# One convolution tap on TensorE instead of two, logarithms in the shared PSUM banks, carries saved by transfers

## The chip, the core and the metric

One core of a Trainium2 chip runs the whole program. The metric is the device time of one execution in microseconds (us). Five engines matter: TensorE (PE in the profile; PEld is its weight load), VectorE (DVE), ScalarE (ACT), GpSimd (POOL) and SyncE (SP), which here only issues transfers. Each runs its own instruction list in order and waits on semaphores that the others raise.

## What is computed

A state-space (Mamba) layer on 2 x 2048 tokens of 256 channels, followed by a mixture of eight experts. The part that the change touches, cut from the reference (L = 2048, DI = 512, DS = 16, DC = 4 taps):

```python
xz = jnp.einsum('bld,pd->blp', xn, in_proj_w)
xi, z = (xz[..., :DI], xz[..., DI:])
xc = lax.conv_general_dilated(jnp.swapaxes(xi, 1, 2), conv_w, (1,), [(DC - 1, 0)], feature_group_count=DI, ...)
xc = jax.nn.silu(jnp.swapaxes(xc + conv_b[None, :, None], 1, 2))
delta = jax.nn.softplus(xp[..., :1] * dt_w[:, 0] + dt_b)
dA = jnp.exp(delta[..., None] * A)
dB = delta[..., None] * Bp[:, :, None, :] * x[..., None]
def step(h, inp):
    dA_t, dB_t, C_t = inp
    h = dA_t * h + dB_t
    return (h, jnp.einsum('bdn,bn->bd', h, C_t))
```

After it come the gate with silu(z), the output projection, two layer norms, the router (top 2 of 8) and the experts.

## The kernel before

**Tiling.** The 4096 tokens are cut into eight sections of 512 (`SEC`). The 512 inner channels are four groups of 128 (`DG`), there are 16 states (`NST`), so a section has 64 steps (`STEPS`): step k handles state n = k // 4 and group g = k % 4. VectorE makes the recurrence over 512 tokens in one scan instruction (`scan`, L1438), which reads the decay that ScalarE made (`exp_decay`, L780, six steps ahead) and the input u that TensorE transposed into a PSUM bank (`make_u`, L1094) from uT, which ScalarE makes, every second state's last quarter GpSimd (`make_uT`, L797 and L620). GpSimd multiplies the states of two steps with C (`make_ch`, L632), and TensorE adds them up in y (`add_y`, L1105), six steps behind (`LAG`).

**A plan orders the rest.** In a section c the four engines also do other sections' work: the front of section f = c + 1 (projection xi, convolution, silu, x_proj, softplus, z, dxT), the back of b = c - 1 (gate, out, residual, x1) and the routing of r = c - 2. `PLAN` (L54) and `LAST_PLAN` (L69) name for each kind of piece the steps at which it is put; every engine walks c and k and issues what is due behind that step's own instructions. A number in `PLAN` is so a place in each engine's own list, not a time. Section 0 has no b and r, section 7 no f.

**Shared banks.** Six PSUM banks hold y and u. All other products of TensorE go through two shared banks in turn, as units in the order of `unit_order` (L89): unit N uses bank N % 2; TensorE raises `filled` with each, waits in `open_bank` until the unit before in that bank is emptied, and the reader raises `emptied` (L415 to L426).

**Convolution.** For f > 0 TensorE makes `PT` = 2 of the four taps, per group, tap and half a matmul of 128 x 256 with a diagonal weight (`convolve`, L1152); VectorE adds tap 2 in the bank (`add_near_tap`, L1452) and tap 3 while it takes the result to SBUF (`add_tap`, L1459). Then ScalarE makes silu of it (`silu_xc`, L861) and of z (L866) between two table loads, at step 26.

**Softplus.** x_proj gives a row dt, which ScalarE takes out (`take_xp`), and which SP stores and loads again into 128 partitions (`spread_dt`, L469; in SP's list ahead of a load of C, `load_c`, L457). ScalarE makes per group the input (L889), its absolute value (L894), exp (L900) and log (L903) in the tile `soft`, which lies on `xi`; VectorE makes delta = max(input, 0) + log (`make_delta`, L1471, both inputs in SBUF); GpSimd makes dx = delta * xc (`make_dx`, L607); TensorE transposes it (`dx_T`, L1193), and ScalarE takes it (`take_dxT`, L907) as the next section's dxT.

**Carry.** At the end of each state's four scans ScalarE copies the last column of four h buffers to `carry` (`save_carry`, L805), which the same state's scans of the next section start from; sections 3 and 7 end a batch row and save nothing. `h` is a ring of `RH` = 8 steps, `ch` a ring of `RC` = 6 pairs, and a scan waits until the copy of two states before is done.

Of the kernel before, what the change touches and what calls it, by code (L numbers as in the profile page):

```python
# [9 lines left out]
ALU = mybir.AluOpType  # L10
# [6 lines left out]
DG = DI // P  # L17
KD = DIM // P
NST = 16
TAPS = 4  # L20
HALO = TAPS - 1
PT = TAPS - 2
# [21 lines left out]
RH = 8  # L44
RC = 6
# [23 lines left out]
LAST_PLAN = {  # L69
    "skip": [6, 6, 7, 7], "x1T": [0, 6], "ygT": [12, 12, 13, 15], "rt": [17], "cnt": [20],  # L70
    "out": [18, 18, 21, 21, 21, 22, 22, 22, 24, 24, 25, 26, 26, 26, 30, 30], "x1T_b": [49, 49], "rt_b": [50],
    "cnt_b": [58], "take_x1T": [6, 6], "take_ygT": [13, 15, 15, 20], "gate_exps": [19], "silu": [26], "rstd2": [33],
    "x1": [45, 45, 46, 47], "take_x1T_b": [48, 48], "gate_exps_b": [52], "gate": [5, 5, 5, 6],
    "choose": [18, 18, 18, 19], "place": [21, 21], "residual": [22, 23, 27, 31], "choose_b": [51, 52, 52, 54],
    "place_b": [59, 59], "gate_inputs": [15], "gates": [21], "dispatch": [22, 22, 26, 26, 32, 36, 37, 38],
    "shift2": [34], "gate_inputs_b": [51], "gates_b": [59], "dispatch_b": [61, 62, 63],
# [12 lines left out]
def unit_order():  # L89
# [70 lines left out]
def build(nc, x, norm_w, norm_b, in_w, conv_w, conv_b, xp_w, dt_w, dt_b, a_log, d_skip, out_w,  # L160
          router_w, router_b, w1, b1, w2, b2, out):
    with ExitStack() as ctx:
# [187 lines left out]
        carry_done = sem("carry_done")  # L350
# [71 lines left out]
        def wait_filled(eng, *name):  # L422
            eng.wait_ge(filled, UNIT[name] + 1)
# [19 lines left out]
        def _(sp):  # L443
# [26 lines left out]

            def load_x(s):
# [33 lines left out]
            for c in range(NSEC):  # L505
# [51 lines left out]
        def _(pool):  # L557
# [46 lines left out]
            def make_dx(f, g):  # L604
                pool.wait_ge(delta_done, DG * f + g + 1)
# [1206 lines left out]
```

## Time and profile before

| | |
|---|---|
| median of three runs | 1293.32 us (1293.3 to 1296.0) |
| the profiled execution, its own time | 1296.53 us |
| its span, from the first to the last instruction | 1294.8 us |
| TensorE's granted clock, mean | 0.962 of full speed |
| scans, first to last | 49.5 to 948.6 us |
| experts and the rest | 948.6 to 1294.8 us |

The profile is of one execution. A row of a window gives its length and the busy time of each engine in it; a row of a timeline gives start, length (from the first start to the last end where several are merged, x2), engine, line, what is written from what, and in brackets how long the engine was idle before it and what released it. Instructions overlap a little at their ends, so distances of starts say what one costs in a row.

### The profile page before, as it was taken

What the parts mean: (1) busy time and instruction counts of PE and PEld (TensorE: products, weight loads), DVE (VectorE), ACT (ScalarE), POOL (GpSimd) and SP (SyncE); (2) the same over time, 40 slices, a digit from 0 to 9 for tenths busy, and PEclk for the clock granted to TensorE, in tenths of its full rate; (3) what the DMA queues carried; (4) which work ended last, traced back from release to release, by engine and by line L of the source; (5) the groups of instructions that cost most, each with busy time, mean ns of one, the idle gap of its engine ahead of it and who ended that gap; (6) DMA issues with size and microseconds to landing.
All of it is one profiled execution on the core that took longest, in us unless ns stands there. A gap on an engine that the chain in (4) does not pass through costs nothing.

```text
span 1294.8 us, 20372 instructions
## 1 busy us (share of the span) xinstructions
PE 1173.3 (91%) x7486; PEld 1008.2 (78%) x7486; DVE 874.7 (68%) x1252; ACT 936.8 (72%) x1599; POOL 865.1 (67%) x561
## 2 busy tenths in 40 slices
PE   8898898899979889997998999898879999999995
PEld 6777797788769778976987897788668777777774
DVE  4697888879888988987898888898861111111125
ACT  4899999999899989989898988998921111111115
POOL 1497877877897798889779978998953221211245
PEclk9998999899989999999999999898989999999998
DMA  3144120121212122111211201133302322333345
GB/s 87 51 125 131 40 76 33 43 88 44 65 43 91 41 67 82 50 51 43 82 39 67 69 33 37 48 115 111 111 25 82 69 54 85 94 102 102 93 123 199
DMA packets 62082, 96.89 MB, mean 75 GB/s; under 512 B 9591, under 2 KB 47628, under 8 KB 61854
## 3 DMA queue, kind: packets, MB, share of 16 engines
q1 hardware_dynamic: 51406, 79.13, 18.7%
q0 software_dynamic: 10032, 15.13, 5.2%
q8 instruction: 60, 0.98, 0.3%
q10 hardware_dynamic: 544, 1.31, 0.3%
q14 instruction: 40, 0.33, 0.1%
HBM read 73.47 MB, written 27.65 MB: 78 GB/s over the span
## 4 chain that ended last, share of the span: by engine, by line
PE 59%; ACT 19%; DVE 8%; POOL 7%; issue 5%; DMA 2%; POOLq 0%; DVEq 0%; ACTq 0%; SPq 0%
PE banks L1423 11%; PE banks L1412 11%; PE banks L1094 10%; PE banks L1105 8%; DVE h L1438 6%; ACT decay L780 6%; ACT uT L797 5%; PE banks L1138 5%; POOL ch L632 3%; PE banks L1208 3%; PE banks L1152 2%; PE banks L1117 2%; PE banks L1162 2%; POOL slot_rows L661 2%; PE banks L1184 2%
## 5 line engine op out<-in xcount | busy, mean ns | idle before, releaser
L632 POOL TENSOR_TENSOR ch<-h,c_bc 128x1024 f32<-128x1024 f32 x255 | 601.8, 2374 | 111.2 <-DVE h L1438 95.6
L1438 DVE TENSOR_TENSOR_SCAN h<-decay,carry,banks 128x512 f32<-128x512 f32 x384 | 474.3, 1265 | 73.0 <-PE banks L1094 47.8
L1094 PE MATMUL banks<-ident,uT 128*128 128x128 f32 x2048 | 330.4, 286 | 75.2 <-DVE h L1438 31.0
L780 ACT ACTIVATE decay<-delta,nega 128x512 f32<-128x512 f32 x512 | 359.6, 713 | 31.2 <-DVE h L1438 28.8
L1094 PEld LDWEIGHTS banks<-ident,uT 128*128 128x128 f32 x2048 | 249.3, 146 | 137.2 <-DVE h L1438 68.0
L1105 PE MATMUL banks<-ident,ch 128*128 128x128 f32 x2048 | 315.3, 281 | 1.7 <-POOL ch L632 1.6
L1105 PEld LDWEIGHTS banks<-ident,ch 128*128 128x128 f32 x2048 | 250.6, 146 | 2.4 <-POOL ch L632 2.4
L1066 ACT ACTIVATE hid<-banks,b_sb 128x640 f32<-128x640 f32 x64 | 50.8, 794 | 221.0 <-PE banks L1412 221.0
L726 POOL DMA_INDIRECT y_rows<-eo_w,gidx x35 | 54.3, 1550 | 202.2 <-DVE eo_w L1730 196.9
L1438 DVE TENSOR_TENSOR_SCAN h<-decay,banks 128x512 f32<-128x512 f32 x128 | 150.7, 1208 | 35.7 <-PE banks L1094 31.1
L797 ACT ACTIVATE uT<-dxT_odd,bcT 128x512 f32<-128x512 f32 x232 | 158.5, 710 | 0.0
L797 ACT ACTIVATE uT<-dxT_even,bcT 128x512 f32<-128x512 f32 x220 | 150.2, 711 | 0.2 <-PE banks L1094 0.2
L1719 DVE TENSOR_TENSOR eo<-banks,b_bc 128x256 f32<-128x256 f32 x40 | 17.0, 424 | 98.4 <-PE banks L1423 98.3
L661 POOL DMA_INDIRECT slot_rows<-rows,slot x64 | 65.4, 1023 | 20.1 <-issue 12.0
L1423 PE MATMUL banks<-w_odd,hid 128*128 128x256 f32 x320 | 70.1, 380 | 1.9 <-ACT hid L1066 1.9
L1423 PE MATMUL banks<-w_even,hid 128*128 128x256 f32 x320 | 70.1, 380 | 1.4 <-ACT hid L1066 1.4
L1412 PE MATMUL banks<-xgT,w_even 128*128 128x320 f32 x256 | 70.3, 433 | 0.9 <-ACT xgT L1057 0.9
L1412 PE MATMUL banks<-xgT,w_odd 128*128 128x320 f32 x256 | 70.1, 432 | 0.0
L1423 PEld LDWEIGHTS banks<-w_odd,hid 128*128 128x128 f32 x320 | 60.5, 190 | 11.2 <-ACT hid L1066 3.1
L1423 PEld LDWEIGHTS banks<-w_even,hid 128*128 128x128 f32 x320 | 60.5, 190 | 10.4 <-ACT hid L1066 2.3
L1709 DVE COPY xgT<-banks 128x640 f32<-128x640 f32 x15 | 12.4, 824 | 81.7 <-PE banks L1398 81.5
L1184 PE MATMUL banks<-in_sb,xnT 128*128 128x256 f32 x256 | 66.6, 388 | 0.0
(183 smaller groups left out, 1528.4 us busy)
## 6 DMA issues: line engine op xcount, KB each, us to landing
c_bc<-c_rows SPq DMA_DIRECT2D x64, 512.0 KB, 3.7
w_even<-in_w_dram SPq DMA_DIRECT2D x8, 1024.0 KB, 6.9
w_odd<-in_w_dram SPq DMA_DIRECT2D x8, 1024.0 KB, 7.5
slot_rows<-rows POOLq DMA_DIRECT2D x1, 5160.0 KB, 25.9
xg<-slot_rows SPq DMA_DIRECT2D x7, 645.0 KB, 4.3
x_in<-in_x_dram SPq DMA_DIRECT2D x8, 512.0 KB, 6.4
xb<-in_x_dram SPq DMA_DIRECT2D x8, 512.0 KB, 7.3
y_rows<-rows SPq DMA_DIRECT2D x8, 512.0 KB, 6.4
```

Source lines behind the costliest of these rows:

```text
L632: pool.tensor_tensor(ch[:, j % RC, :, :], h[:, k % RH:k % RH + 2, :], c_bc[:, q % RB, n % 2:n % 2 + 1, :].to_broadcast([P, 2, SEC]), ALU.m ...
L661: pool.indirect_dma_start(slot_rows[:, :], bass.IndirectOffsetOnAxis(ap=slot[:, i, k:k + 1], axis=0), rows[:, i, k, :], None, bounds_check ...
L726: pool.indirect_dma_start(y_rows[:, :], bass.IndirectOffsetOnAxis(ap=gidx[:, e % 2, t:t + 1], axis=0), eo_w[:, e % 2, t, :], None, bounds_ ...
L780: act.activation(decay[:, k % RD, :], delta[:, c % 2, g, :], ACT.Exp, scale=nega[:, n % NST, g:g + 1]).then_inc(decay_done, 1)
L797: act.activation(uT[:, n % 2, i, :], source, ACT.Copy, scale=bcT[:, c % 2, i, 1 + n % NST:2 + n % NST]).then_inc(uT_act, 1)
L1094: mm = pe.transpose(u_ps[k % 2][:, tcol(i)], uT[:, n % 2, i, g * P:(g + 1) * P], ident[:, :])
L1105: mm = pe.matmul(y_ps[i][:, g * P:(g + 1) * P], ch[:, j % RC, k % 2, tcol(i)], ident[:, :], is_transpose=True, start=False, stop=(k % STEP ...
L1138: mm = pe.matmul(bank[:, half_of(h)], in_sb[:, k, g * P:(g + 1) * P], xnT[:, k, half_of(h)], start=(piece == 0), stop=(k == KD - 1), skip_ ...
L1184: mm = pe.matmul(bank[:, half_of(h)], xnT[:, k, tcol(i)], in_sb[:, k, DI + h * HALF_SEC:DI + (h + 1) * HALF_SEC], start=(piece == 0), stop ...
L1412: mm = pe.matmul(banks[:, 2 * (m % 2) + a, 0:HALF], w1_sb[e % 2][:, kd, m * P:(m + 1) * P], xgT[:, e % 2, kd, a * HALF:(a + 1) * HALF], st ...
L1423: mm = pe.matmul(banks[:, 4 + (ST * e + t) % 2, 0:DIM], hid[:, m, t * P:(t + 1) * P], w2_sb[e % 2][:, m, :], start=(m == 0), stop=(m == HG ...
L1438: dve.tensor_tensor_scan(h[:, k % RH, :], decay[:, k % RD, :], u_ps[k % 2], start, ALU.mult, ALU.add).then_inc(scans, 1)
```

## The change

TensorE keeps one tap (`PT` = 1) for f > 0, and VectorE adds `NEAR` = 2 near taps in the bank and then the last. The logarithm of the softplus is written to a shared bank, as a unit "ln" of the order that TensorE doesn't fill; VectorE makes delta from there, and its end marks the bank empty, which ScalarE, GpSimd and TensorE wait for. SP saves the carries by transfers, with four semaphores in turn; the rings become `RH` = 12 steps and `RC` = 4 pairs, so that a scan waits for the transfer of three states before. The plan is made anew.

```diff
-PT = TAPS - 2
+PT = 1
+NEAR = HALO - PT
...
-RH = 8
-RC = 6
+RH = 12
+RC = 4
+RK = 4
...
-    "ygT": [10, 11, 12, 13], "conv": [13, 14, 15, 15, 17, 17, 19, 19, 20, 20, 21, 22, 23, 23, 23, 25], "rt": [26],
+    "ygT": [10, 11, 12, 13], "conv": [14, 15, 17, 19, 20, 22, 23, 25], "rt": [25],
...
-    "z": [44, 45, 45, 45, 46, 46, 48, 48, 48, 48, 49, 50, 53, 54, 54, 54], "dxT": [56, 57, 58, 58], "xnT": [61, 62],
+    "z": [43, 43, 44, 44, 44, 44, 45, 45, 51, 51, 51, 51, 52, 52, 53, 53], "dxT": [55, 57, 58, 58], "xnT": [60, 61],
...
-    "abs": [46, 47, 47, 48], "soft": [47, 47, 47, 50], "take_xpT": [43], "rstd2": [39], "x1": [54, 54, 58, 58],
+    "abs": [45, 47, 47, 47], "soft": [46, 47, 48, 49], "take_xpT": [43], "rstd2": [42], "x1": [55, 57, 57, 58],
...
-    "tap": [18, 18, 20, 20, 24, 24, 26, 26], "choose": [27, 28, 28, 29], "place": [33, 33],
-    "residual": [29, 31, 34, 36], "delta": [51, 51, 52, 53], "take_z": [47, 51, 53, 55], "shift1": [17],
-    "gate_inputs": [29], "gates": [34], "dispatch": [34, 36, 36, 40, 40, 43, 50, 50], "dx": [49, 50, 50, 52],
-    "shift2": [50], "input": [46, 48, 48, 48],
+    "tap": [16, 16, 18, 20, 20, 21, 24, 24, 24, 25, 25, 26], "choose": [28, 28, 28, 29], "place": [33, 34],
+    "residual": [31, 31, 34, 36], "delta": [49, 49, 50, 50], "take_z": [44, 45, 52, 54], "shift1": [15],
+    "gate_inputs": [29], "gates": [34], "dispatch": [34, 36, 36, 40, 40, 42, 50, 50], "dx": [47, 49, 50, 50],
+    "shift2": [42], "input": [45, 45, 46, 46],
...
+                for j in due(c, k, "soft"):
+                    order += [("ln", f, j - 1)] if j else []
+                    order += [("ln", f, j)] if j == DG - 1 else []
...
+            def save_carry(n):
+
+                if is_saved(n):
+                    sp.wait_ge(scans, DG * (n + 1))
+                    first = DG * n % RH
+                    with nc.allow_non_contiguous_dma(reason="one number per scan"):
+                        sp.dma_start(carry[:, n % NST, :], h[:, first:first + DG, SEC - 1]).then_inc(carry_done[n % RK], 16)
...
+                    save_carry(NST * c + 2 * j)
+                    save_carry(NST * c + 2 * j + 1)
                     if 8 * c + RB + j < ALL // 8:
                         load_c(8 * c + RB + j)
...
             def make_dx(f, g):
-                pool.wait_ge(delta_done, DG * f + g + 1)
+                if f:
+                    wait_emptied(pool, "ln", f, g)
+                else:
+                    pool.wait_ge(delta_done, g + 1)
...
-                    act.activation(soft[:, g, 0:SEC], soft[:, g, 0:SEC], ACT.Ln, bias=1.0).then_inc(soft_ln, 1)
+                    result = soft[:, g, 0:SEC]
+                    if f:
+                        least(act, emptied_by("ln", f, g), UNIT["ln", f, g] // 2)
+                        result = bank_of("ln", f, g)
+                    act.activation(result, soft[:, g, 0:SEC], ACT.Ln, bias=1.0).then_inc(soft_ln, 1)
...
-                    if n and k % DG == 2:
-                        save_carry(n - 1)
...
-                if g == 0 and n >= 2:
-                    least(dve, carry_done, SAVED[n - 2])
+                if g == 0 and n >= RH // DG:
+                    least(dve, carry_done[(n - RH // DG) % RK], 16 * SAVED[n - RH // DG])
...
-            def add_near_tap(f, g):
-
+            def add_near_tap(f, g, m):
+
+                j = PT + m
                 wait_filled(dve, "conv", f, g)
-                dve.scalar_tensor_tensor(out=bank_of("conv", f, g), in0=xi[:, g, PT:PT + SEC],
-                                         scalar=cw_sb[:, g, PT:PT + 1], in1=bank_of("conv", f, g),
+                least(dve, near_tap, NEAR * (DG * (f - 1) + g) + m if m else 0)
+                dve.scalar_tensor_tensor(out=bank_of("conv", f, g), in0=xi[:, g, j:j + SEC],
+                                         scalar=cw_sb[:, g, j:j + 1], in1=bank_of("conv", f, g),
                                          op0=ALU.mult, op1=ALU.add).then_inc(near_tap, 1)
...
-                                         in1=soft[:, g, 0:SEC], op0=ALU.max, op1=ALU.add).then_inc(delta_done, 1)
+                                         in1=bank_of("ln", f, g), op0=ALU.max, op1=ALU.add)\
+                    .then_inc(emptied_by("ln", f, g), 1)
```

`LAST_PLAN` is made anew too: its silu goes from step 26 to 20, its gate inputs from 15 to 17, and its x1, routing and dispatch move by up to three steps.

## Rows read from the trace of the kernel before

**Rows 1.** The page, part 1: busy us (share of the span) xinstructions.

```profile
PE 1173.3 (91%) x7486; PEld 1008.2 (78%) x7486; DVE 874.7 (68%) x1252; ACT 936.8 (72%) x1599; POOL 865.1 (67%) x561
```

**Rows 2.** Sections 2 and 3 as windows: length, PE PEld DVE ACT POOL busy, clock, DMA.

```profile
271.60:387.60 116.00, 105.13 (x764) 92.70 (x763) 101.21 (x130) 107.71 (x191) 97.98 (x61) 0.97 0.19 62
387.60:503.10 115.50, 105.42 (x765) 93.21 (x763) 101.73 (x128) 107.33 (x177) 98.52 (x61) 0.97 0.19 61
```

**Rows 3.** VectorE's timeline in section 3, steps 17 to 20: start, length, engine, line, work.

```profile
417.72 2.45 DVE L1438 TENSOR_TENSOR_SCAN h<-decay,carry,banks 128x512 f32<-128x512 f32 x2 [0.25 <-PE banks L1094]
420.09 0.73 DVE L1452 SCALAR_TENSOR_TENSOR banks<-xi,cw_sb,banks 128x512 f32<-128x512 f32 x1
420.94 0.75 DVE L1459 SCALAR_TENSOR_TENSOR xc<-xi,cw_sb,banks 128x512 f32<-128x512 f32 x1
421.60 2.45 DVE L1438 TENSOR_TENSOR_SCAN h<-decay,carry,banks 128x512 f32<-128x512 f32 x2
```

**Rows 4.** Timelines of TensorE, ScalarE and again TensorE in section 3, steps 20 to 32.

```profile
422.93 0.66 PE L1094 MATMUL banks<-ident,uT 128*128 128x128 f32 x4 [0.52 <-DVE h L1438]
...
435.64 0.72 ACT L861 ACTIVATE xc<-xc,cb_sb 128x512 f32<-128x512 f32 x1 [0.16 <-DVE xc L1459]
...
444.60 0.63 PE L1094 MATMUL banks<-ident,uT 128*128 128x128 f32 x4 [1.82 <-DVE h L1438]
```

**Rows 5.** Windows of section 3, steps 47 to 52: columns as in rows 2.

```profile
471.70:482.10 10.40, 6.69 (x44) 5.96 (x43) 8.72 (x8) 10.40 (x18) 9.60 (x6) 0.86 0.20 62
482.10:491.40 9.30, 8.35 (x49) 7.51 (x49) 9.30 (x9) 8.82 (x15) 8.89 (x8) 0.79 0.05 17
```

**Rows 6.** TensorE's timeline in section 3, steps 51 to 59.

```profile
480.80 1.08 PE L1094 MATMUL banks<-ident,uT 128*128 128x128 f32 x4 [3.71 <-ACT uT L797]
...
482.53 1.06 PE L1094 MATMUL banks<-ident,uT 128*128 128x128 f32 x4
...
496.62 1.14 PE L1193 MATMUL banks<-ident,xi 128*128 128x128 f32 x8 [1.66 <-ACT dxT_even L907]
```

**Rows 7.** Timelines of VectorE (scans 52 and 60) and ScalarE (x1) in section 3.

```profile
481.98 1.28 DVE L1438 TENSOR_TENSOR_SCAN h<-decay,carry,banks 128x512 f32<-128x512 f32 x1 [0.66 <-ACT decay L780]
...
488.25 1.52 ACT L831 ACTIVATE rows<-xb,shift,rstd 128x512 f32<-128x512 f32 x2 [0.48 <-POOL shift L602]
...
498.29 4.79 DVE L1438 TENSOR_TENSOR_SCAN h<-decay,carry,banks 128x512 f32<-128x512 f32 x4 [2.27 <-ACT decay L780]
```

**Rows 8.** Groups by line, shapes apart: xcount | busy us, mean ns | idle before.

```profile
L1152 PE MATMUL banks<-xi,conv_diag 128*128 128x256 f32 x248 | 65.6, 381 | 0.0
...
L1471 DVE SCALAR_TENSOR_TENSOR delta<-delta,xi 128x512 f32<-128x512 f32 x28 | 38.2, 1382 | 0.0
...
L1459 DVE SCALAR_TENSOR_TENSOR xc<-xi,cw_sb,banks 128x512 f32<-128x512 f32 x30 | 22.4, 747 | 5.8 <-PE banks L1152 2.8
...
L1452 DVE SCALAR_TENSOR_TENSOR banks<-xi,cw_sb,banks 128x512 f32<-128x512 f32 x28 | 20.4, 730 | 0.0
...
L805 ACT ACTIVATE carry<-h 128x4 f32<-128x4 f32 x96 | 18.7, 195 | 0.0
```

**Rows 9.** First softplus input to first dxT copy, sections 3 and 1: all; L1471 alone.

```profile
468.70:496.00 27.30, 21.53 (x139) 19.05 (x137) 24.83 (x22) 26.82 (x45) 25.90 (x17) 0.87 0.09 29
236.30:263.30 27.00, 20.76 (x139) 19.17 (x137) 20.90 (x22) 27.00 (x48) 21.79 (x15) 0.87 0.06 23
...
468.70:496.00 27.30, 6.68 (x4) 0.87 0.09 29
236.30:263.30 27.00, 2.74 (x4) 0.87 0.06 23
```

**Rows 10.** Transfers: dt and dtb loads (KB, us to landing), landing of L457.

```profile
xi<-dt_rows SPq DMA_DIRECT2D x7, 256.0 KB, 3.4
...
dtb_sb<-in_dt_b_dram SPq DMA_DIRECT2D x1, 2.0 KB, 2.4
...
DMA to landing us min/median/max: 3.3/3.7/8.3
```

More of the change, by code:

```diff
@@ L68 @@
+    "gate_inputs": [29], "gates": [34], "dispatch": [34, 36, 36, 40, 40, 42, 50, 50], "dx": [47, 49, 50, 50],
+    "shift2": [42], "input": [45, 45, 46, 46],
 }
 LAST_PLAN = {
[L70 to L73, printed above, removed]
+    "skip": [6, 6, 7, 7], "x1T": [0, 6], "ygT": [12, 12, 14, 16], "rt": [17], "cnt": [19],
@@ L74 @@
+    "out": [18, 18, 21, 21, 21, 22, 22, 22, 24, 24, 25, 26, 26, 26, 30, 30], "x1T_b": [46, 48], "rt_b": [50],
+    "cnt_b": [58], "take_x1T": [11, 11], "take_ygT": [13, 15, 15, 20], "gate_exps": [19], "silu": [20], "rstd2": [32],
+    "x1": [44, 45, 46, 47], "take_x1T_b": [49, 49], "gate_exps_b": [61], "gate": [5, 5, 5, 6],
     "choose": [18, 18, 18, 19], "place": [21, 21], "residual": [22, 23, 27, 31], "choose_b": [51, 52, 52, 54],
-    "place_b": [59, 59], "gate_inputs": [15], "gates": [21], "dispatch": [22, 22, 26, 26, 32, 36, 37, 38],
@@ L76 @@
-    "shift2": [34], "gate_inputs_b": [51], "gates_b": [59], "dispatch_b": [61, 62, 63],
+    "place_b": [59, 59], "gate_inputs": [17], "gates": [19], "dispatch": [22, 22, 26, 26, 29, 33, 34, 35],
+    "shift2": [36], "gate_inputs_b": [53], "gates_b": [59], "dispatch_b": [60, 61, 62],
 }
@@ L140, with fills, is_saved @@
 UNIT = {name: n for n, name in enumerate(ORDER)}
+def fills(name):
+    return sum(1 for other in ORDER[:UNIT[name] + 1] if other[0] != "ln")
+def is_saved(n):
+    return (n // NST) % PERB != PERB - 1
 def saved(n):
-    return sum(1 for m in range(n + 1) if (m // NST) % PERB != PERB - 1)
+    return sum(1 for m in range(n % RK, n + 1, RK) if is_saved(m))
 SAVED = [saved(n) for n in range(NSEC * NST)]
@@ L349, in build @@
         scans = sem("scans")
-        carry_done = sem("carry_done")
+        carry_done = [sem(f"carry_done_{s}") for s in range(RK)]
         ch_done = sem("ch_done")
@@ L422, in wait_filled @@
         def wait_filled(eng, *name):
-            eng.wait_ge(filled, UNIT[name] + 1)
+            eng.wait_ge(filled, fills(name))
         def wait_emptied(eng, *name):
@@ L776, in exp_decay @@
                 c, n, g = k // STEPS, k // DG, k % DG
-                if k % STEPS < DG:
-                    act.wait_ge(delta_done, DG * c + g + 1)
+                if k % STEPS < DG and c:
+                    wait_emptied(act, "ln", c, g)
+                if k < DG:
+                    act.wait_ge(delta_done, g + 1)
                 least(act, scans, k - RD + 1)
@@ L798, in make_uT @@
                                scale=bcT[:, c % 2, i, 1 + n % NST:2 + n % NST]).then_inc(uT_act, 1)
-            def save_carry(n):
-                if (n // NST) % PERB != PERB - 1:
-                    act.wait_ge(scans, DG * (n + 1))
-                    first = DG * n % RH
-                    act.activation(carry[:, n % NST, :], h[:, first:first + DG, SEC - 1], ACT.Copy)\
-                        .then_inc(carry_done, 1)
             def front_rstd(s):
@@ L1457, in add_tap @@
                 wait_filled(dve, "conv", f, g)
-                least(dve, near_tap, DG * (f - 1) + g + 1 if f else 0)
+                least(dve, near_tap, NEAR * (DG * (f - 1) + g + 1) if f else 0)
                 dve.scalar_tensor_tensor(out=xc[:, g, :], in0=xi[:, g, HALO:], scalar=cw_sb[:, g, HALO:TAPS],
@@ L1645, in _ @@
                         for j in due(c, k, "tap"):
[L1646 removed]
+                            if j % (NEAR + 1) < NEAR:
+                                add_near_tap(f, j // (NEAR + 1), j % (NEAR + 1))
+                            else:
+                                add_tap(f, j // (NEAR + 1))
                     if b >= 0:
```

13 lines of the change are left out of this document (6 added, 7 removed).

## The prediction

> **What bounds the kernel now.** I read the page first: TensorE is busy 91% of the span, the other engines 67 to 72%, which makes a change that takes matmuls away look good [rows 1]. A share of the whole span says nothing about a place, so I cut the scan phase into its sections (a section is 512 tokens, 64 scan steps) and asked for the busy time in each. Sections 2 and 3 last 116.0 and 115.5 us, and no engine fills one: in section 3 TensorE is busy 105.4, ScalarE 107.3, VectorE 101.7, GpSimd 98.5 us [rows 2]. So the limit changes within a section, and the order of the work decides. Two stretches matter here.
>
> The convolution stretch, steps 16 to 26. In VectorE's timeline scans and taps stand back to back; the one wait is 0.25 us [rows 3]. TensorE waits for VectorE there (0.52 us at 422.93) [rows 4]. The last tap then frees ScalarE's silu, which had waited 0.16 us for it, and ScalarE's run of silus, table load, decays and uT ends where TensorE makes the input of scan 32 (TensorE idle 1.82 us, to 444.60) [rows 4]. So the end of the fourth group's taps carries the section on.
>
> The softplus stretch, steps 46 to 60. ScalarE is busy in practically all of it: 10.40 of 10.40 and 8.82 of 9.30 us in its first half [rows 5]. It ends where TensorE waits 1.66 us for ScalarE to empty a bank of dxT [rows 6], and scan 60 after that by 2.27 us [rows 7].
>
> **TensorE makes one tap, not two.** Per later section 8 of 16 matmuls go, 56 in seven sections; a matmul is two records here, so 112 records at 65.6/248 = 0.265 us: 29.6 us of TensorE's time, 4.2 a section [rows 8]. All of it lies at steps 13 to 25, where VectorE is the late one; what can be had on the path is the 0.25 us wait [rows 3]. I take -0.25 us a section; the other end, all 4.2 us, is a rival below.
>
> **VectorE adds one tap more per group.** Four instructions a section. Nearest row: the near tap, 0.73 us [rows 8]. By the timeline a near tap and the dependent tap start 0.85 us apart, and that tap and the next scan 0.66 us [rows 3], so 4 x 0.66 = 2.6 to 4 x 0.85 = 3.4 us; I take 2.85, since of the four added ones some stand before another tap and some before a scan. With the -0.25: **+2.6 us a section**, and nothing hides it: VectorE has no gap there, and all that follows (silu, x_proj, dt, softplus) hangs on the fourth group. Times seven sections that convolve for a next one: **+18.2 us**.
>
> **Logarithms to the shared banks.** The softplus result then comes to VectorE from PSUM, not SBUF. Nearest row for the new form (one input in each) is the tap, 747 ns; now the line takes 1382 in the mean [rows 8], and the four of section 3 take 6.68 us together [rows 9], for 3.0 in the new form: VectorE gains 3.7 us. The rule for such waits is in the Trainium skill, "SBUF — State Buffer", section "Who interferes with whom": a VectorE instruction with two SBUF inputs contends with GpSimd reads, one with a single SBUF input doesn't. The trace agrees (6.68 us where GpSimd is full of products and dispatch, 2.74 in section 1 without dispatch), and credited in full that gain would take 3.7 us from the sum for each section like the third.
>
> I credit none of it, because the trace has the trial in it. In section 1 there is no dispatch on GpSimd, and the same four took 2.74 us [rows 9]. From the first softplus input to the first dxT copy that section took 27.0 us, section 3 27.3, with VectorE busy 20.90 against 24.83 us, and ScalarE busy 27.00 and 26.82 [rows 9]. ScalarE's program sets this stretch.
>
> What happens to ScalarE's program? The same 4 inputs, 4 absolutes, 4 exponentials, 4 logarithms; the plan starts the inputs one step earlier, at step 45, ahead of a uT that stood outside the stretch, and it loses a 0.48 us wait for GpSimd's shift [rows 7] (moved to step 42). The inputs can't start earlier, though: the dt row lands 3.4 us after its issue [rows 10], and that is where the first one starts now. Three new waits come in. A logarithm waits until the bank's last user is done, and logarithms 2 and 3 until delta 0 and 1 are added; behind it stand decays and uT, for which TensorE waits. Delta 1 waits at step 49 for logarithm 1, which stands in ScalarE's list behind all inputs, all absolutes and three exponentials; behind that delta stand scans 50 and 51. And dx on GpSimd is put at step 47, ahead of the delta it needs; behind it stands the product for steps 48 and 49, which TensorE wants only six steps later. Against that, deltas and dx are through earlier. Bounds: -0.5 us (the 0.48 us wait) to +2.3 us (the 2.27 us at scan 60 once more) [rows 7]. I take **+0.5**, nearer the low end, since ScalarE's sum hardly changes: 7 x 0.5 = **+3.5 us**, from -4 to +16.
>
> **Last columns by transfers.** ScalarE loses 96 copies of 195 ns [rows 8], 16 in a section, 3.1 us at most. Sections 3 and 7 save none already, and section 3 is 115.5 us where section 2, with 16 copies, is 116.0 [rows 2]: so the price lies between 0 and -0.5 us. I take -0.1, as ScalarE waits for scans elsewhere in the section: six times, **-0.6 us**. SP's queue gets 96 transfers, two a turn ahead of a c_bc load, which waits longer anyway, for GpSimd's product. Such a transfer is 512 elements of 4 bytes; the nearest row, a load of 512 elements into 128 partitions, landed in 2.4 us, and the slowest c_bc load in 8.3 [rows 10]. A scan needs it eight steps later (ring of 12), at least 8 x 2.45 / 2 = 9.8 us [rows 3]. So no wait, from 0 to +1 us a section if it goes late. Fewer buffers for ch (4 pairs, not 6) cost nothing while TensorE trails by three pairs.
>
> **Last section.** Its plan is shifted, not its work; I take 0, and as an estimate of its bound one wait of this kind, 1.66 us [rows 6], either way. The expert phase after it is untouched.
>
> **Sum.** +18.2 + 3.5 - 0.6 = +21 us. The profiled execution took 1296.5 us (span 1294.8), 3.2 over the median of 1293.3; it becomes 1317.6, and the median **1314.4 us**.
>
> **Rivals.** (1) Faster: the softplus stretch gives more than the taps take. Section 3 has 0.66 + 2.27 us of VectorE waiting before scans 52 and 60 [rows 7] and 3.7 us of slow deltas [rows 9]: 6.6 us. It decides where over 2.6 of these come back. All of it would be -4.0 x 7 = -28 us, 1265; half, 1288. For it: deltas and dx come earlier. Against: section 1 against 3 [rows 9]. 8%.
> (2) TensorE bounds throughout, and its 29.6 us come back: 1264 us. For it: 91% busy [rows 1]; against: TensorE waits for VectorE in the very stretch [rows 4]. 3%. The Trainium skill's "Perfetto Trace Analysis", section "Identifying the Most-Contended Engine", says to optimise the engine of highest occupancy first, by weight loads where it is TensorE; the section rows speak against that here.
> (3) VectorE's total decides: +28 x 0.73 and -(38.2 - 28 x 0.747) = +20.4 - 17.3 = +3 us, 1296 us. For it: VectorE's row is full in the taps [rows 3]. Against: section 1 [rows 9]. 6%.
> (4) Slower still: TensorE idles more, and its clock falls. It ran at 1.2 GHz after its 3.71 us idle at 480.80, granted 0.79 in that stretch [rows 5, 6], and a step (u and y) then took 1.73 us (480.80 to 482.53) [rows 6] against some 1.2 of a scan [rows 3]. Four such steps more in each section, in the taps or after the new wait of delta: 4 x 0.5 x 7 = +14 us: 1328 us. Point of decision: an idle time of TensorE of some 3 us where there was none. 15%.
> That the transfers are late and each scan group waits is the change not doing what it says: within (4)'s size.
>
> **Chances.** Forecast 68%, rivals 8, 3, 6, 15. The range leaves out (1), (2), half of (3) and the worst of (4): 1297 to 1336. Anything within 0.2% (2.6 us) of before can't be told from no change. Faster: 8 + 3 = 11%. Same: 5%, most of (3). Slower: 84%.
>
> **What would show it.** Right: VectorE's row in steps 16 to 26 has twelve taps back to back and lasts 2.6 us more, and ScalarE stays full from the first input to the first dxT copy in about 27 us. Logarithm readers take about 0.74 us. No scan waits for a transfer. Wrong: the taps' stretch grows by less than 2 us, that run from input to dxT copy is clearly under 27 us, or new idle time of TensorE stands before scans with a clock below 1.

## The result and the profile after

The changed kernel takes 1318.68 us (1317.32 to 1321.18) against 1293.5 for the kernel before in the same comparison: ratio 1.0192, 95% interval 1.0173 to 1.0212. Its profiled span is 1315.6 us, 20.8 more than before; the profile of before is of one of its slower executions (1296.5 us) and that of after of its fastest (1317.3), so the spans differ by 4 us less than the medians, which are 25.2 us apart.

Part 1 of the page after (busy us, share of the span, instructions), with the line of all transfers:

```profile
PE 1157.7 (88%) x7374; PEld 981.4 (75%) x7374; DVE 876.5 (67%) x1280; ACT 927.7 (71%) x1503; POOL 860.7 (65%) x561
...
DMA packets 112769, 97.07 MB, mean 74 GB/s; under 512 B 60279, under 2 KB 98316, under 8 KB 112542
```

TensorE and ScalarE lose 15.6 and 9.1 us of work, VectorE has only 1.8 us more [rows 1], and the kernel is 25 us slower. So it wasn't the amount of work that decided. Sections 2 and 3 as windows, and the run from the first softplus input to the first dxT copy of section 3 (columns as in rows 2):

```profile
277.19:398.07 120.88, 105.57 (x750) 92.19 (x747) 100.80 (x133) 107.42 (x177) 98.26 (x61) 0.94 0.23 60
398.07:517.37 119.30, 102.30 (x745) 88.96 (x746) 100.67 (x133) 106.73 (x176) 97.92 (x60) 0.97 0.19 59
481.64:510.23 28.59, 19.57 (x134) 17.18 (x132) 21.71 (x22) 28.18 (x45) 26.07 (x18) 0.88 0.08 28
```

Sections 2 and 3 grow by 4.9 and 3.8 us [rows 2]; the run grows from 27.30 to 28.59 us, although VectorE has 3.1 us less to do in it [rows 9]. The groups of the changed lines (columns as in rows 8):

```profile
L1176 PE MATMUL banks<-xi,conv_diag 128*128 128x256 f32 x136 | 39.3, 384 | 3.2 <-ACT ygT L938 3.2
...
L1478 DVE SCALAR_TENSOR_TENSOR banks<-xi,cw_sb,banks 128x512 f32<-128x512 f32 x56 | 41.5, 742 | 3.0
L1485 DVE SCALAR_TENSOR_TENSOR xc<-xi,cw_sb,banks 128x512 f32<-128x512 f32 x30 | 21.9, 729 | 3.5 <-PE banks L1176 2.8
L1497 DVE SCALAR_TENSOR_TENSOR delta<-delta,banks 128x512 f32<-128x512 f32 x28 | 18.6, 685 | 32.3 <-ACT banks L929 32.3
...
L929 ACT ACTIVATE banks<-xi 128x512 f32<-128x512 f32 x28 | 15.8, 578 | 0.0
```

112 matmul records are gone (248 to 136), as counted. Delta takes 685 ns instead of 1382 [rows 8], but VectorE now stands 32.3 us ahead of it, waiting for the logarithms: the shorter work turned into a wait. VectorE's timeline in section 3, steps 17 to 20, where two added near taps stand in a row and scans follow without a gap:

```profile
427.26 1.60 DVE L1478 SCALAR_TENSOR_TENSOR banks<-xi,cw_sb,banks 128x512 f32<-128x512 f32 x2
428.77 2.45 DVE L1462 TENSOR_TENSOR_SCAN h<-decay,carry,banks 128x512 f32<-128x512 f32 x2
431.14 0.72 DVE L1485 SCALAR_TENSOR_TENSOR xc<-xi,cw_sb,banks 128x512 f32<-128x512 f32 x1
```

Where the 20.8 us went, by the starts of the scans in VectorE's timelines, summed over sections 0 to 6 (after less before): steps 0 to 16 -1.7; **the taps, 16 to 27, +17.0**; 27 to 41 -3.9; **the softplus stretch, 41 to 60, +14.7**; 60 to 64 -0.5. Then section 7 -2.4, what follows the last scan -2.2, ahead of the first -0.3.

Section 3 in detail, in us from its first scan (387.59 before, 398.07 after), all from the timelines; c_bc is the load of C, the row is the dt row, and the last column is the last experiment, e12:

| event | before | after | e12 |
|---|---|---|---|
| scan 16 | 28.63 | 28.03 | 28.03 |
| scan 27 | 47.93 | 49.80 | 49.80 |
| ScalarE copies the dt row out of its bank | 72.48 | 75.17 | 75.17 |
| scan 41 | 74.32 | 75.83 | 75.82 |
| SP issues the c_bc load | 74.62 | 77.10 | 77.37 |
| SP issues the row's store | 75.00 | 77.47 | 75.78 |
| SP issues the row's load | 77.64 | 80.12 | 76.93 |
| first softplus input | 81.09 | 83.57 | 81.39 |
| first dxT copy | 108.41 | 112.16 | 110.91 |
| scan 60 | 110.70 | 114.46 | 113.21 |

Scan 41 comes 1.5 us later, the first softplus input 2.5. Between them lies one chain. The queues of SP and then GpSimd's and ScalarE's timelines after, in the same time:

```profile
475.17 0.32 SPq L472 DMA_DIRECT2D c_bc<-c_rows  x1
475.54 0.29 SPq L481 DMA_DIRECT2D dt_rows<-bt  x1
475.88 0.33 SPq L477 DMA_DIRECT2D c_rows<-bt  x1
478.19 0.34 SPq L484 DMA_DIRECT2D xi<-dt_rows  x1
```

```profile
470.44 4.70 POOL L660 TENSOR_TENSOR ch<-h,c_bc 128x1024 f32<-128x1024 f32 x2
475.10 1.04 POOL L648 TENSOR_TENSOR uT<-dxT_odd,bcT 128x512 f32<-128x512 f32 x1
```

```profile
473.24 0.59 ACT L894 ACTIVATE bt<-banks 33x512 f32<-33x512 f32 x1 [0.18 <-PE banks L1186]
...
478.85 0.71 ACT L827 ACTIVATE uT<-dxT_odd,bcT 128x512 f32<-128x512 f32 x1
481.64 1.52 ACT L911 ACTIVATE delta<-xi,dtb_sb,dtw_sb 128x512 f32<-128x512 f32 x2 [2.08 <-DMA xi<-dt_rows]
```

The row is out of its bank at 473.83, yet its store leaves at 475.54: in SP's list it stands behind a load of c_bc, and that load leaves 0.03 us after GpSimd's second product ends (470.44 + 4.70). The row then lands, and ScalarE, whose list holds nothing else ahead of the inputs, stands idle for 2.08 us. The waits of the whole kernel after (us in total, times, longest):

```profile
DVE h L1462 <- PE banks L1118: 44.6, 52, 3.3
...
DVE delta L1497 <- ACT banks L929: 32.3, 21, 2.6
...
ACT delta L911 <- DMA xi<-dt_rows: 11.6, 6, 2.9
```

In the waits of the kernel before, the answer to the last line is this one:

```profile
ACT delta L889 <- DMA xi<-dt_rows: 0.9, 1, 0.9
```

VectorE's waits name no carry ahead of a scan.

### The profile page after: what moved, and what is told of

Same layout as the page of the kernel before. It is cut to its first block, busy times and chain, and to the rows that moved or that the text cites. A ratio compares the mean times of both kernels' runs of the same rounds, so it can differ in the third digit from the quotient of the medians.

```text
span 1315.6 us, 20232 instructions
## 1 busy us (share of the span) xinstructions
PE 1157.7 (88%) x7374; PEld 981.4 (75%) x7374; DVE 876.5 (67%) x1280; ACT 927.7 (71%) x1503; POOL 860.7 (65%) x561
## 4 chain that ended last, share of the span: by engine, by line
PE 57%; ACT 16%; DVE 13%; issue 7%; DMA 5%; POOL 2%; POOLq 0%; DVEq 0%; SPq 0%; ACTq 0%
PE banks L1118 11%; PE banks L1436 11%; DVE h L1462 10%; PE banks L1447 9%; PE banks L1129 8%; ACT decay L810 4%; PE banks L1162 4%; ACT uT L827 3%; PE banks L1208 3%; PE banks L1186 2%; PE banks L1232 2%; PE banks L1141 2%; DMA xi<-dt_rows 2%; ACT delta L911 2%; DMA dt_rows<-bt 1%
## 5 line engine op out<-in xcount | busy, mean ns | idle before, releaser
L1118 PEld LDWEIGHTS banks<-ident,uT 128*128 128x128 f32 x2048 | 241.6, 145 | 167.4 <-DVE h L1462 129.4
L1129 PE MATMUL banks<-ident,ch 128*128 128x128 f32 x2048 | 311.8, 278 | 4.9 <-POOL ch L660 4.9
L1129 PEld LDWEIGHTS banks<-ident,ch 128*128 128x128 f32 x2048 | 247.1, 144 | 6.1 <-POOL ch L660 6.1
L1208 PE MATMUL banks<-in_sb,xnT 128*128 128x256 f32 x256 | 72.9, 428 | 0.0
```

The lines of the kernel that those rows point to most:

```text
L1118: mm = pe.transpose(u_ps[k % 2][:, tcol(i)], uT[:, n % 2, i, g * P:(g + 1) * P], ident[:, :])
L1129: mm = pe.matmul(y_ps[i][:, g * P:(g + 1) * P], ch[:, j % RC, k % 2, tcol(i)], ident[:, :], is_transpose=True, start=False, stop=(k % STEP ...
L1208: mm = pe.matmul(bank[:, half_of(h)], xnT[:, k, tcol(i)], in_sb[:, k, DI + h * HALF_SEC:DI + (h + 1) * HALF_SEC], start=(piece == 0), stop ...
```

## The experiments

The theory after comparing the two traces: the taps and the softplus stretch add up, each on its own path; the taps by VectorE's added instructions, the softplus stretch by the order of ScalarE's list. Rival A: TensorE idles more and its clock falls. Rival B: the new waits on the banks cost it. Rival C: the carries or the last plan did it. Ratios are to the kernel before, run beside each. Of `PLAN` and `LAST_PLAN` the diffs show only entries that change.

### e1: the taps alone

```diff
-PT = TAPS - 2
+PT = 1
+NEAR = HALO - PT
...
-    "conv": [13, 14, 15, 15, 17, 17, 19, 19, 20, 20, 21, 22, 23, 23, 23, 25]
-    "tap": [18, 18, 20, 20, 24, 24, 26, 26]
+    "conv": [14, 15, 17, 19, 20, 22, 23, 25]
+    "tap": [16, 16, 18, 20, 20, 21, 24, 24, 24, 25, 25, 26]
```

> The kernel before with the taps alone: TensorE makes one tap, VectorE three, at the steps of the changed plan; logarithms, carries and all else as before. Theory (VectorE is the late one in steps 16 to 26, and nothing hides its added tap): steps 16 to 26 of sections 0 to 6 last 2.45 us more each, as in the changed kernel, so 17 us in all, 1310 us (1307 to 1313), and the softplus stretch (steps 41 to 63) is as long as before. Rival (the added tap is hidden or paid back by TensorE's 4.2 us a section, and the loss lies in the softplus stretch): under 1298 us.

Measured: 1318.81 us, ratio 1.0170 (1.0145 to 1.0196), above the 1307 to 1313 expected. Steps 16 to 27 grew by 17.0 us over seven sections, as expected, and the run in softplus stayed at 26.7 to 27.4 us in sections 2 to 6. But another 7.2 us came up in steps 27 to 32, in sections 3 to 6. Section 3 of e1, taps and the steps behind them, as windows (columns as in rows 2), and then TensorE's timeline at their border:

```profile
423.02:444.80 21.78, 16.30 (x109) 13.52 (x108) 21.25 (x26) 18.27 (x31) 16.61 (x10) 0.93 0.13 49
444.80:457.29 12.49, 12.49 (x69) 11.57 (x69) 9.59 (x28) 11.32 (x16) 5.73 (x5) 0.71 0.00 1
```

```profile
441.61 1.05 PE L1095 MATMUL banks<-ident,uT 128*128 128x128 f32 x4 [2.02 <-DVE h L1439]
442.45 1.06 PE L1106 MATMUL banks<-ident,ch 128*128 128x128 f32 x4
...
452.71 0.60 PE L1095 MATMUL banks<-ident,uT 128*128 128x128 f32 x4
```

TensorE had waited 2.02 us for VectorE; from 441.61 four matmuls take 1.05 us instead of 0.60, and at 452.71 0.60 again; TensorE has no idle time left in the second stretch. That is rival A, the clock's lower level of 1.2 GHz, behind the taps: 2.7 us in this section. In sections 1 and 2 of e1 the clock fell too (0.79 and 0.86 in steps 27 to 32), but TensorE had idle time left there, and these steps took the same 9.78 us as before. The kernel after stands at a granted clock of 1.00 in the same two stretches of its section 3 (426.10 to 457.66), and its steps 27 to 32 grew by nothing. TensorE's timeline of after at this border:

```profile
443.49 1.95 PE L1250 MATMUL banks<-rw_sb,x1T 128*128 128x8 f32 x16 [0.83 <-DVE xc L1485]
...
447.37 0.66 PE L1118 MATMUL banks<-ident,uT 128*128 128x128 f32 x4 [1.00 <-DVE h L1462]
```

Its plan has the router's matmuls (`rt`) at step 25, e1 the old 26: they split the gap in two, of 0.83 and 1.00 us. The split alone doesn't keep the clock up, though: e12 has the same places there and nearly the same two gaps, and in its section 4 the clock falls (its rows stand below). Why it fell in e1 and hardly in the changed kernel stays open.

### e2: the carries alone

```diff
-RH = 8
-RC = 6
+RH = 12
+RC = 4
+RK = 4
...
+                    save_carry(NST * c + 2 * j)
+                    save_carry(NST * c + 2 * j + 1)
...
-                    if n and k % DG == 2:
-                        save_carry(n - 1)
```

> The kernel before with the last columns saved by SP's transfers, rings of 12 steps and 4 pairs; all else as before. Theory (ScalarE's copies lay where it waited for scans, a transfer lands in some 2 us and has eight steps): within 2 us of 1293.5. Rival A (ScalarE is the limit all through, 16 x 0.195 us a section come back): 1293.5 - 6 x 3.1 = 1275 us. Rival B (scans wait for transfers, or smaller ch ring stalls GpSimd): over 1297 us.

Measured: 1292.94 us, ratio 0.9982 (0.9968 to 0.9996), so between 0.5 and 4.1 us less. The row's store stands 0.65 us after scan 41 in section 3, 0.68 before: 96 transfers and the new rings don't hold the row up. That half of rival C falls.

### e3: the change without its third tap

```diff
-PT = 1
+PT = 2
```

> The changed kernel with two taps on TensorE again, convolution and taps at the steps of the plan before; logarithms in the banks, carries by transfers and the rest of the changed plan stay. Theory: the 17 us of the taps come back, 1318.7 - 17 = 1302 us (1299 to 1305); what stays over 1293.5 is the softplus stretch. Rival (parts hide each other: with the softplus stretch longer, the taps no longer matter): 1315 or more.

(with the `conv` and `tap` places of before). Measured: 1302.97 us, ratio 1.0054 (1.0034 to 1.0074). Steps 16 to 27 are back within 0.3 us; steps 41 to 60 still cost 12.0 us over seven sections. So the two parts are apart: this is what the softplus part costs without the taps. In its section 3 the row's store leaves at 75.45 us (before 75.00) although scan 41 is 0.5 us earlier than before, ScalarE stands idle for 2.10 us ahead of the first input, and the run takes 28.57 us: the loss doesn't need the added tap.

### e4: the logarithms back in SBUF, the new plan kept

```diff
...
-                    if f:
-                        least(act, emptied_by("ln", f, g), UNIT["ln", f, g] // 2)
-                        result = bank_of("ln", f, g)
...
-                                         in1=bank_of("ln", f, g), op0=ALU.max, op1=ALU.add)\
-                    .then_inc(emptied_by("ln", f, g), 1)
+                                         in1=soft[:, g, 0:SEC], op0=ALU.max, op1=ALU.add).then_inc(delta_done, 1)
```

> The changed kernel with the logarithms in SBUF again (no units of the shared banks, delta from two SBUF inputs), but the changed plan. VectorE's four deltas then take up to 6.7 us a section instead of 2.75. Theory (the plan of the softplus stretch costs the 2 us a section, neither the banks nor VectorE's waits for the port decide it): 1318.7 within 4 us. Rival A (the waits on the banks are the loss): 1318.7 - 15 = 1304 us. Rival B (VectorE is the limit there): 1318.7 + 5 x 3.7 = 1337 us.

Measured: 1324.27 us, ratio 1.0218 (1.0195 to 1.0242), 5.6 us more than after where at most 4 were expected. VectorE's delta lines and its wait for the logarithm:

```profile
L1486 DVE SCALAR_TENSOR_TENSOR delta<-delta,xi 128x512 f32<-128x512 f32 x28 | 30.0, 1092 | 32.2 <-ACT xi L918 32.2
```

The wait, 32.2 us, is the same without banks: it comes from the plan, and rival B falls. With the same plan delta takes 1092 ns from SBUF and 685 from PSUM. The Trainium skill, "SBUF — State Buffer", section "Who interferes with whom", says that a VectorE instruction with two SBUF inputs contends with GpSimd instructions that read SBUF, and one with at most one SBUF input, outside the modes that use two ports, doesn't; these two rows agree. In the kernel's time it is worth little: steps 41 to 60 cost 17.9 us over seven sections here and 14.7 after, and the intervals of the two ratios overlap.

### e5: the last plan alone

```diff
-    "cnt_b": [58], "take_x1T": [6, 6], "take_ygT": [13, 15, 15, 20], "gate_exps": [19], "silu": [26], "rstd2": [33],
+    "cnt_b": [58], "take_x1T": [11, 11], "take_ygT": [13, 15, 15, 20], "gate_exps": [19], "silu": [20], "rstd2": [32],
```

(and the other entries of `LAST_PLAN`, in the kernel before.)

> The kernel before with the changed kernel's plan of the last section alone. Theory: the 2.4 us by which section 7 became shorter (1.7 of them in steps 27 to 31, where the silu of z now stands six steps earlier) are its own: 1293.5 - 2.4 = 1291 us (1289.5 to 1293). Rival (they come from fewer waits carried over from section 6, or from the carries): no change, 1293.5 within 1 us.

Measured: 1294.33 us, ratio 0.9998 (0.9988 to 1.0008). The profile has section 7 2.3 us shorter (2.4 in the changed kernel), but ten runs show no gain: missed. A gain read from one profiled execution was no gain of the median. The other half of rival C falls with it.

### e6: z later, as in the plan before

The first thing that differs in steps 41 to 46 after is VectorE's copies of z, which wait for TensorE.

```diff
-    "take_z": [44, 45, 52, 54]
+    "take_z": [46, 47, 52, 54]
```

> The changed kernel with VectorE's copies of the first two z pieces at steps 46 and 47 instead of 44 and 45, where it waits for TensorE (3.6 us a section between steps 41 and 46). Theory (what follows hangs on ScalarE's run from the landing of the dt row, so the waits only move): steps 41 to 46 lose 3.6 us, steps 46 to 60 gain about as much, the whole 1318.7 within 4 us. Rival (VectorE's waits add up): 1318.7 - 7 x 3.6 = 1294 us.

Measured: 1318.29 us, ratio 1.0176 (1.0159 to 1.0193), as expected no change. Against the changed kernel steps 41 to 46 fell by 13.0 us over the sections, and 46 to 52 grew by 12.6: the wait only moved.

### e7, e9, e10: inputs later, the row's product earlier, both

e7 puts the inputs and absolutes at the steps of before; e9 the product x_proj, its copy and its transpose; e10 both.

```diff
-    "abs": [45, 47, 47, 47], "input": [45, 45, 46, 46]
+    "abs": [46, 47, 47, 48], "input": [46, 48, 48, 48]
...
-    "xp": [35, 36, 36, 38, 38, 39, 39, 39], "take_xp": [41], "xpT": [41]
+    "xp": [34, 35, 37, 37, 37, 38, 38, 38], "take_xp": [40], "xpT": [40]
```

> The changed kernel with softplus inputs and absolutes at the steps of the plan before (46 to 48, not 45 to 47), so that a decay and a uT stand ahead of the first input while ScalarE waits some 2 us for the dt row. Theory (that idle time of ScalarE is a loss, since its run sets the stretch): the run from input to dxT copy falls from 28.7 to about 27.5 us, 1 us a section, 1318.7 - 7 = 1312 us (1309 to 1315). Rival (the run has slack elsewhere, or the waits on decays grow): 1318.7 within 2 us.

> After, with the dt row's product (xp), its copy (take_xp at step 40, not 41) and its transpose at the steps of before. Theory: the 2.1 us that the softplus stretch (scans 41 to 60) grew by in a section are two terms read from the anchors of section 3: the row is copied 1.2 us later after scan 41 (first input 7.73 us after that scan, before 6.77: +0.96), and a decay and uT that stood ahead of the first input now stand behind it (run from first input to first dxT copy 28.6 us, before 27.32: +1.28). This kernel undoes the first alone: scan 60 comes about 1 us earlier in each of seven sections, -7 us, 1312 us. Rival (the new waits of logarithms and deltas alone make the 2.1 us): 1318.7 +- 2. Rival (any gain goes back in TensorE's clock, as when the inputs were put later): 1316 to 1320, the run shorter, steps 27 to 32 longer.

> The kernel of e9_row_earlier with the inputs and absolutes at the steps of before too (46 and later): both terms undone. Theory: first input 6.8 us after scan 41, no ScalarE idle ahead of it, run about 27.3 us, so -2.1 us a section, -14 us: 1304 us, which is the taps alone (+17.0) less nothing but the clock. Rival (the clock takes back what the order gives): 1312 to 1318, with half-clock stretches after the taps (steps 27 to 32), as in the kernel with the taps alone (1318.8).

Measured: e7 1321.41 us, ratio 1.0198 (1.0172 to 1.0223); e9 1321.25, 1.0204 (1.0182 to 1.0225); e10 1322.63, 1.0219 (1.0197 to 1.0241). None is faster than the changed kernel: three misses. In e7 the run takes 27.8 to 28.5 us in sections 2 to 6 (after: 28.6 to 28.9), but the first input starts no earlier than the row allows, and steps 27 to 32 and what follows the last scan are 3.4 and 3.6 us longer than after. e9 tells why the rest didn't come: the row is copied 0.87 us earlier in section 3 (74.30), and its store still leaves at 77.46, where it left at 77.47. SP's queue of e9 there (scan 0 of its section 3 at 402.29):

```profile
479.37 0.32 SPq L472 DMA_DIRECT2D c_bc<-c_rows  x1
479.74 0.29 SPq L481 DMA_DIRECT2D dt_rows<-bt  x1
```

So the theory of the row's product falls. What holds the row is the c_bc load in front of it, and GpSimd's product in front of that, which ends at 77.1 us of the section after and in e9, and at 74.6 before. GpSimd's list moved by the whole 2.5 us that the taps cost. What VectorE's scans had gained by step 41, 1 us of the 2.5 [the table above], they give back at the row. The earlier product costs as well: steps 27 to 41 take 4.1 us more than after over seven sections of e9 and of e10, which is all that e10 wins in steps 41 to 60 (4.0 us).

### e8: a shorter softplus, in the kernel before

If ScalarE's list bounds the stretch, less work there must show. In the kernel before, ln(1 + exp(x)) in two activations, without absolute value and without VectorE's delta (it holds while exp(x) doesn't overflow):

```diff
+                if f and part == 0:
+                    act.activation(soft[:, g, 0:SEC], dt_row(f), ACT.Exp, bias=dtb_sb[:, g:g + 1],
+                                   scale=dtw_sb[:, g:g + 1]).then_inc(soft_exp, 1)
+                elif f:
+                    act.wait_ge(soft_exp, DG * f + g + 1)
+                    act.activation(delta[:, f % 2, g, :], soft[:, g, 0:SEC], ACT.Ln, bias=1.0).then_inc(delta_done, 1)
...
-    "abs": [46, 47, 47, 48], "delta": [51, 51, 52, 53], "input": [46, 48, 48, 48], "dx": [49, 50, 50, 52]
+    "abs": [], "delta": [], "input": [], "dx": [48, 49, 49, 50]
```

> The kernel before with the softplus of sections 1 to 7 as ln(1 + exp(x)) in two activations a group: the input and absolute steps (8 activations of 0.7 us a section) and VectorE's four deltas are left out; dx one to two steps earlier. Theory (ScalarE's run from the dt row to the dxT copies, 27 us, sets steps 46 to 60): the run falls to about 21.5 us, the section by 3.5 to 5.6 us, in all 1293.5 - 25 to 39 = 1255 to 1269 us. Rival (TensorE or VectorE sets the stretch as well): over 1285 us.

Measured: 1281.51 us, ratio 0.9897 (0.9879 to 0.9916): faster than both kernels, less than expected. Sections 0 and 1 lose 4.6 and 4.9 us, sections 2 to 6 only 0.4 to 1.6. ScalarE's and TensorE's timelines in section 3:

```profile
472.47 0.71 ACT L797 ACTIVATE uT<-dxT_odd,bcT 128x512 f32<-128x512 f32 x1
478.02 1.52 ACT L831 ACTIVATE rows<-xb,shift,rstd 128x512 f32<-128x512 f32 x2 [4.84 <-POOL shift L602]
```

```profile
480.27 1.12 PE L1111 MATMUL banks<-ident,ch 128*128 128x128 f32 x4 [5.38 <-POOL ch L632]
```

In sections 0 and 1, which have no dispatch, the gain is what was expected with ScalarE's work as the bound (3.5 to 5.6 us). e8 takes VectorE's deltas away too, but VectorE was busy for only 20.90 of 27.00 us in section 1's run [rows 9]. From section 2 on GpSimd's list holds the stretch in this trace: ScalarE waits 4.84 us for the shift, TensorE 5.38 us for a product, both of which stand behind dx and dispatches there.

### e11: the shift and the dx out of the way

The kernel of e8, with these entries moved:

```diff
-    "rstd2": [39], "shift2": [50], "dispatch": [34, 36, 36, 40, 40, 43, 50, 50], "dx": [48, 49, 49, 50]
+    "rstd2": [42], "shift2": [42], "dispatch": [34, 36, 36, 40, 40, 42, 57, 58], "dx": [48, 49, 50, 51]
```

> The kernel of e8_short_softplus with the row statistics and shift2 at step 42 (not 50), the last two dispatches at 57 and 58 (not 50), and dx at 48, 49, 50, 51. Theory: ScalarE bounds the softplus stretch and what took the gain back in sections 2 to 6 was its 4.4 to 4.8 us wait for shift2, which stood behind dx and dispatches on GpSimd. Then sections 2 to 6 gain as sections 0 and 1 did (4.6 and 4.9 us), where they gained 0.4 to 1.6: -3.5 x 5 = -17 us against e8_short_softplus, 1264 us. Rival (GpSimd's total is the next bound whatever its order, or TensorE waits for ch): ScalarE's wait moves to another product of GpSimd and the time stays at 1276 or above.

Measured: 1345.09 us, ratio 1.0393 (1.0370 to 1.0415): far off, by my own edit. ScalarE's timeline, and GpSimd's:

```profile
484.26 0.71 ACT L797 ACTIVATE uT<-dxT_odd,bcT 128x512 f32<-128x512 f32 x1
501.40 0.81 ACT L831 ACTIVATE rows<-xb,shift,rstd 128x512 f32<-128x512 f32 x1 [16.43 <-DMA slot_rows<-rows,slot]
```

```profile
497.62 1.04 POOL L661 DMA_INDIRECT slot_rows<-rows,slot  x1 [0.17 <-issue]
498.97 0.97 POOL L661 DMA_INDIRECT slot_rows<-rows,slot  x1 [0.30 <-issue]
```

The shift is no longer waited for, but x1 at step 54 writes the buffer that the two dispatches read, and those now leave at steps 57 and 58. The dispatches must stand ahead of x1; how much GpSimd's list would give in another order stays open.

### e12: the dt row ahead of the c_bc load

The changed kernel, with one move in SP's list:

```diff
-                    if c < LAST and 8 * j <= PLAN["take_xp"][0] < 8 * (j + 1):
-                        wait_emptied(sp, "xp", f)
-                        spread_dt(f)
                     save_carry(NST * c + 2 * j)
                     save_carry(NST * c + 2 * j + 1)
+                    if c < LAST and 8 * (j + 1) <= PLAN["take_xp"][0] < 8 * (j + 2):
+                        wait_emptied(sp, "xp", f)
+                        spread_dt(f)
                     if 8 * c + RB + j < ALL // 8:
                         load_c(8 * c + RB + j)
```

> After, with one thing moved: in SP's list the store and load of the dt row stand one turn earlier, ahead of a c_bc load instead of behind it. Theory: in the sections from 2 on the row is late not because of its product but because its store stands behind that c_bc load, which waits until GpSimd has finished a product: in after's section 3 the row was copied at 75.17 (us from the section's start), the product ended at 77.06, the store left at 77.47 and ScalarE stood 2.08 us idle ahead of its first softplus input. GpSimd's products moved by the taps' whole 2.46 us (74.60 to 77.06) where scan 41 moved by 1.51. With the row first, the store leaves at about 75.3, ScalarE's idle of 1.9 to 2.9 us in sections 2 to 6 falls to about nothing, and scan 60 comes 2 us earlier in five sections: -10 us, 1308.5 us. In section 1 (idle 0.19) nothing changes. Rival (the softplus stretch is held by the new waits of logarithms and deltas and by GpSimd's list itself): the idle moves to waits on decays inside the run, and the time stays at 1315 to 1321.

Measured: 1310.22 us (1309.86 to 1310.59), ratio 1.0118 (1.0100 to 1.0135): 8.5 us less than the changed kernel, where 10 were expected. SP's queue in section 3, and ScalarE's timeline:

```profile
473.17 0.24 SPq L481 DMA_DIRECT2D dt_rows<-bt  x1
473.46 0.32 SPq L477 DMA_DIRECT2D c_rows<-bt  x1
474.32 0.34 SPq L484 DMA_DIRECT2D xi<-dt_rows  x1
474.76 0.38 SPq L472 DMA_DIRECT2D c_bc<-c_rows  x1
```

```profile
478.17 0.71 ACT L827 ACTIVATE uT<-dxT_odd,bcT 128x512 f32<-128x512 f32 x1
478.78 1.50 ACT L911 ACTIVATE delta<-xi,dtb_sb,dtw_sb 128x512 f32<-128x512 f32 x2
```

ScalarE's idle ahead of the inputs is gone in every section, and the first input starts 2.2 us earlier in section 3 (the table). Over seven sections, steps 41 to 60 now cost 2.4 us instead of 14.7. In sections 2 to 6 alone, steps 27 to 60 cost 9.8 us after and nothing here (-0.1). Part of the gain is given back: steps 27 to 32 are 3.0 us longer than in the kernel before, with TensorE's clock granted 0.76, 0.82 and 0.77 there in sections 4 to 6; and in sections 3 and 5 the run waits 1.3 to 1.6 us for scans at its decays. Steps 27 to 32 of e12's section 4, and TensorE's timeline ahead of them:

```profile
564.58:575.61 11.03, 11.03 (x65) 9.98 (x65) 9.12 (x28) 10.88 (x15) 6.48 (x5) 0.76 0.04 0
```

```profile
560.32 1.95 PE L1250 MATMUL banks<-rw_sb,x1T 128*128 128x8 f32 x16 [0.83 <-DVE xc L1485]
...
564.08 1.11 PE L1118 MATMUL banks<-ident,uT 128*128 128x128 f32 x4 [0.88 <-DVE h L1462]
```

## Why the prediction came out, and which step of it failed

The median was forecast at 1314.4 us and came out at 1318.7, within the range; the profile's span grew by 20.8 us where the sum said 21, the median by 25.2. The agreement is partly luck: one term was four times too small, and against it stood some 10 us of gains in the profile that the sum didn't have (steps 0 to 16, 27 to 41, section 7, what follows the last scan).

**The taps: right.** +18.2 us forecast, +17.0 measured (2.47 a section where 2.6 was said); e1 alone gives the same 17.0, and e3 gives it back. A near tap takes 0.742 us of VectorE [rows 8: 0.730], back to back with what follows, and the matmuls taken from TensorE (26.3 us less in the convolution's row, 29.6 forecast) are worth nothing there. Rival (2) falls with it. The Trainium skill, "Perfetto Trace Analysis", section "Identifying the Most-Contended Engine", says to optimise the engine of highest occupancy first, with weight loads among the measures for TensorE; TensorE stood highest here by either (91%, weight loads 78% [rows 1]), and relieving it by 15.6 us went with 25 us more.

**The softplus stretch: the term that was mis-sized.** "I take +0.5 ... 7 x 0.5 = +3.5 us"; measured +14.7, or 2.1 a section, near the upper bound of 2.3; counted from the end of the taps (steps 27 to 60) it is +10.9. The step that failed is the reason given for it, that "ScalarE's sum hardly changes". ScalarE is full as forecast, 28.18 us busy in a run of 28.59, but the forecast sign of a run of about 27 us didn't come: what changed is where the run starts and what stands in it. The prediction saw that the dt row's landing starts the inputs, and that the c_bc load waits for GpSimd's product; it did not join the two, though the row stands behind that load in SP's list. So the row moved with GpSimd's list by the taps' whole 2.5 us, what the scans had gained by step 41 was lost at it, and ScalarE stood idle 1.9 to 2.9 us in sections 2 to 6, because the new plan puts the inputs ahead of a decay and a uT (0.71 and 0.71 us) that had filled that time. These then stood inside the run, which grew by 1.3; the prediction had named the uT and gave it no price of its own. In e3, without the tap, the row is as late for the scans and the run as long, and e2 and e4 rule out the carries and the banks: the order of the lists is what costs. e12 takes the wait away, and steps 27 to 60 cost 2.0 us, near the 2.9 forecast for them (3.5 - 0.6).

**VectorE's gain credited with nothing: right.** 3.1 us less work in the run, and no time won: the deltas wait for ScalarE's logarithms instead, as long with banks as without (e4). Rivals (1) and (3) needed that gain on the path. e8 agrees from the other side, in sections 0 and 1.

**Carries: right.** -0.6 us said, 0.5 to 4.1 us less measured (e2).

**Last section: open in size.** 0 +- 1.66 said; the profile has -2.4, but e5 shows no gain of the median.

**Rival (4), the clock.** Forecast for the whole change at 1328 us. The mean clock hardly moved there (0.962 before, 0.961 after); it fell in e1 instead (0.948, 7.2 us in steps 27 to 32), behind an idle time of 2.02 us where the prediction named some 3. So the taps alone cost as much as the whole change (1.0170 and 1.0192, with overlapping intervals). In e12 it took 3.0 us back.

**Open:** why the clock falls in some kernels and sections with the same gaps and not in others; and why GpSimd's products gained nothing by step 41 where the scans gained 1 us.

## What to carry to other kernels

A step in a fixed plan starts at the latest of several lists, so follow each input of the stretch's first instruction back through every queue, SP's too: a transfer of 2 KB stood behind a load that waited for a product on another engine, and moving it ahead gave 8.5 us, while no shift of compute steps tried here (e6, e7, e9, e10) gave anything. Work taken from an engine that was not the last in its stretch turned into a wait there (32.3 us at delta). And where one edit raises one engine's work in a full stretch, price that first: the taps' 17 us were to be had from one row's 0.73 us.

## What the runs showed of the hardware that was not expected

- The logarithm of 128x512 written to PSUM took 578 ns (after), the same to SBUF 617 (in e4). Delta with one input in PSUM took 685 ns, less than the 747 ns of the tap that the prediction took for it [rows 8].
- A transfer of 512 single elements landed in 2.0 us (median of 96), less than the 2.4 of the nearest row [rows 10]. The longest took 15.6 us, and VectorE's waits name none of them.
- The dt row's store and the issue of its load lay 2.65 us apart with a 512 KB load of c_bc issued just ahead, and 1.15 us where it was issued after them (e12).
- After a wait of TensorE of 2.02 us at 441.61 in e1 its matmuls ran at the lower clock, and got back to the higher one while it was busy without a gap; the steps 27 to 32 took 12.49 us at a granted 0.71, and 9.79 at 1.00 after. In section 4 of e12 waits of 0.83 and 0.88 us stood ahead of a fall as well (11.03 us at 0.76), in section 3 of after waits of 0.83 and 1.00 us ahead of none.
